# Two vector sums per half become one three-term reduce over the transposed tile

## The chip, the cores and the metric

The kernel runs on one core of a Trainium2 chip. The metric is device time in microseconds for one execution; the times given are those of three runs. The profile is of one further execution of the same program.

## What is computed

The reference has two layers with residuals. The first is a low-rank mixer conditioned on a vector, and the second is an LSTM over 1024 steps whose gates need the hidden state of the step before. Cut to the recurrence, which is what the change touches:

```
xz = jnp.einsum('ntd,dk->ntk', x, Wx) + b
def step(carry, xz_t):
    prev_h, prev_c = carry
    z = xz_t + prev_h @ Wh
    ai, af, ao, ag = jnp.split(z, 4, axis=1)
    i = jax.nn.sigmoid(ai); f = jax.nn.sigmoid(af); o = jax.nn.sigmoid(ao)
    g = jnp.tanh(ag)
    next_c = f * prev_c + i * g
    next_h = o * jnp.tanh(next_c)
    return ((next_h, next_c), next_h)
```

There are 8 sequences (NB), 512 hidden units and so 2048 gate values per sequence and step.

## The kernel before

Time runs in 32 blocks (a hardware loop, `Fori`) of 32 steps that are written out in the loop's body. Each engine has its own copy of the loop and its own order of instructions, written by hand; semaphores that count steps join them. The mixer of a later block and the input projection of the next one are cut into pieces that TensorE does between the recurrent products of each step.

One step goes as follows. The hidden state is kept as two fp16 numbers, a high part and what is left over (`h_st`, 16 columns for each chunk of 128 hidden units: 8 high, 8 rest). TensorE takes these 16 columns as stationary weights and streams the recurrent matrix through them (`recur`, L749): 64 products of 256 columns, in groups of four that lie beside each other in the array, each writing its own band of 32 partitions. The gates are computed in two halves, each with its own PSUM bank (`z_bank`): half 0 holds hidden chunks 0 and 1, half 1 chunks 2 and 3. `z_ps[half]` says that a bank is complete.

VectorE then transposes the bank in 32 by 32 blocks into `zt[half]` (`to_lanes`, L877). In `zt` each of 8 chunks has 32 columns: 8 sums from the high part, 8 from the rest, 16 that are zero. `add_projection` (L882) adds the first 8 to the projected input of the step (`xc`), giving `u`; `add_low` (L887) adds the next 8, giving `z`. ScalarE takes `z` through Tanh (L845, called tanh0 and tanh1 for the halves), makes the output gate (L848), and, when VectorE has made `parts` (L893) and the new cell (L900, cell0 and cell1), takes Tanh of the cell (L851). VectorE multiplies both to the new hidden state (L908, L909) and forms the rest part (L916), which lets TensorE start the next step. Sigmoids are done through Tanh, with the factors folded in.

The two halves are interleaved in VectorE's queue. T0 and T1 are the two transposes, in this order with what follows: T0, u0, z0, T1, parts0, u1, cell0, z1, then the new hidden state of half 0, parts1, and so on. `xc` is a copy that ScalarE makes once per step (`xz_step`, L809) out of `xz`, where the projection of 64 steps lies with the time as innermost dimension, so that one step's values are 64 numbers (256 bytes) apart.

Of the kernel before, what the change touches and what calls it, by code (L numbers as in the profile page):

```python
# [23 lines left out]
def lowrank_mixer_then_lstm(nc, x, cond, base_up, base_down, ln_gamma, ln_beta, W1, bias1,  # L24
# [35 lines left out]
    with ExitStack() as ctx:  # L60
        def sb(name, shape, dt):
            return ctx.enter_context(nc.sbuf_tensor(name, shape, dt))
# [457 lines left out]
        vm = take(2 * BR, NB, TB)  # L520
        y_t = take(P, P)
        y_n = [take(P, D) for _ in range(TT)]
        h_st = sb("h_st", [P, 2, KC, 2 * NB], F16)
        zt = [sb(f"zt{i}", [P, 8, 32], F32) for i in range(2)]
        u = [sb(f"u{i}", [P, 8, NB], F32) for i in range(2)]
        z = [sb(f"z{i}", [P, 8, NB], F32) for i in range(2)]
        gt = [sb(f"gt{i}", [P, 10, NB], F32) for i in range(2)]
        os_ = [sb(f"os{i}", [P, 2, NB], F32) for i in range(2)]
        parts = [sb(f"parts{i}", [P, 4, NB], F32) for i in range(2)]
        cell2 = [g[:, 8:10, :] for g in gt]  # L530
        xc = sb("xc", [P, NCB, NB], F32)
        hc = sb("hc", [P, 2, KC, NB], F32)
        tc = [sb(f"tc{i}", [P, 2, NB], F32) for i in range(2)]

# [3 lines left out]
        state_ok = sem("state_ok")  # L538
        z_ps = pair("z_ps")
        zt_ok = pair("zt_ok")  # L540
        u_ok = pair("u_ok")
        z_ok = pair("z_ok")
        gt_ok = pair("gt_ok")
        parts_ok = pair("parts_ok")
# [50 lines left out]
        with nc.Block() as block:  # L595
# [65 lines left out]
            def _(pe):  # L661
# [81 lines left out]
                def recur(parity, n_half, chunks, start=False, stop=False):  # L743


                    for kb in chunks:
                        for part in range(2):
                            for q in range(KC):
                                mm = nc.tensor.matmul(  # L749
                                    z_bank[n_half][32 * q:32 * q + 2 * NB, 0:256], h_st[:, parity, kb, :],  # L750
                                    wh_v[part][:, kb, :, q, 64 * n_half:64 * n_half + 64],
                                    start=(start and kb == chunks[0] and part == 0),
                                    stop=(stop and kb == chunks[-1] and part == 1), tile_position=(0, 32 * q))
                    return mm
# [28 lines left out]
            @block.scalar  # L783
            def _(act):
                gate_s = act.alloc_register("gate_s")
                proj_s = act.alloc_register("proj_s")
                act.reg_load(gate_s, gate_scale[0:1, 0:1].bitcast(U32))
                act.reg_load(proj_s, w_scale[0:1, 0:1].bitcast(U32))

                def mix(m, s):  # L790
                    for B in (2 * s, 2 * s + 1) if s < 2 else ():
                        act.wait_ge(xT_ps, m * KC + (B + 1))
                        nc.scalar.activation(xT[:, B, :], mix_out(B)[:, 0:TOK], ACT.Copy).then_inc(xT_ok, 1)
                    for lc in range(KC):
                        if s == last_step(MID_AT, lc):
                            act.wait_ge(mid_ps, m * KC + (lc + 1))
                            nc.scalar.activation(midT[:, lc, :], mix_out(5 + lc)[:, 0:TOK], ACT.Gelu).then_inc(mid_ok, 1)

                def take_projection(m, turn):

                    for i in range(2):
                        cb = 2 * turn + i
                        act.wait_ge(proj_ps, m * NCB + (cb + 1))
                        nc.scalar.activation(xz[:, cb, :, bass.ds((m & 1) * TB, TB)],  # L804
                                             proj_bank[i][:, 0:TOK].rearrange("p (b t) -> p b t", t=TB), ACT.Identity,
                                             bias=bias_z[:, cb:cb + 1], scale=proj_s).then_inc(proj_ok, 1)

                def xz_step(pos):
                    nc.scalar.activation(xc[:], xz[:, :, :, bass.ds(pos, 1)].rearrange("p a b t -> p a (b t)"),  # L809
                                         ACT.Copy).then_inc(xc_ok, 1)  # L810

                def take_y(n, k):
                    tt, B = k // KC, k % KC
                    act.wait_ge(y_ps, n * (TT * KC) + (k + 2))
                    if B == 0:
                        act.wait_ge(y_free[tt], n + 1)
                    nc.scalar.activation(y_n[tt].rearrange("a (q B p) -> a B q p", q=KC, B=KC)[:, B],
                                         y_bank[:, 0:P].rearrange("a (q p) -> a q p", q=KC), ACT.Copy,
                                         scale=1.0 / H_SCALE).then_inc(y_ok, 1)

                act.sem_inc(y_ok, 1)
                for s in range(MIX_END):
                    mix(0, s)
                for s in range(TB):
                    mix(1, s)
                    if s % KC == KC - 1:
                        take_projection(0, s // KC)

                with act.Fori(0, NBLK) as n:
                    for s in range(TB):  # L830
                        t = n * TB + s

                        if s > 0:
                            xz_step((n & 1) * TB + s)
                        else:
                            act.wait_ge(h0_in, 1)
                            xz_step((n & 1) * TB)
                        mix(n + 2, s)
                        if s % KC == KC - 1:
                            take_projection(n + 1, s // KC)  # L840
                        if s % KC == 1:
                            take_y(n, s // KC)
                        for half in range(2):
                            act.wait_ge(z_ok[half], t + 1)
                            nc.scalar.activation(gt[half][:, 0:8, :], z[half][:], ACT.Tanh, scale=gate_s).then_inc(gt_ok[half], 1)  # L845

                            act.wait_ge(gt_ok[half], t + 1)
                            nc.scalar.activation(os_[half][:], gt[half][:, 4:6, :], ACT.Copy, bias=0.5 * H_SCALE,  # L848
                                                 scale=0.5 * H_SCALE)
                            act.wait_ge(cell_ok[half], t + 1)  # L850
                            nc.scalar.activation(tc[half][:], cell2[half], ACT.Tanh, scale=0.5).then_inc(tc_ok[half], 1)  # L851
                for k in range(TT * KC):
                    take_y(NBLK, k)

            @block.vector
            def _(dve):
# [17 lines left out]

                def to_lanes(half, t):
                    dve.wait_ge(z_ps[half], t + 1)  # L876
                    nc.vector.transpose(zt[half][:].rearrange("p a b -> p (a b)"),  # L877
                                        z_bank[half][:, 0:256]).then_inc(zt_ok[half], 1)

                def add_projection(half, t):  # L880
                    dve.wait_ge(zt_ok[half], t + 1)
                    nc.vector.tensor_tensor(u[half][:], zt[half][:, :, 0:NB],  # L882
                                            xc[:, 8 * half:8 * half + 8, :], ALU.add).then_inc(u_ok[half], 1)

                def add_low(half, t):
                    dve.wait_ge(u_ok[half], t + 1)
                    nc.vector.tensor_tensor(z[half][:], zt[half][:, :, NB:2 * NB], u[half][:],  # L887
                                            ALU.add).then_inc(z_ok[half], 1)

                def cell_parts(half, t):  # L890

# [20 lines left out]
                def h_rest(half, par, t):  # L912

                    ch = slice(2 * half, 2 * half + 2)
                    dve.wait_ge(h32_ok[half], t + 1)
                    nc.vector.tensor_tensor(h_st[:, 1 - par, ch, NB:2 * NB], hc[:, par, ch, :],  # L916
                                            h_st[:, 1 - par, ch, 0:NB], ALU.subtract).then_inc(h_ok[half], 1)

                nc.vector.memset(h_st[:], 0.0).then_inc(state_ok, 1)
# [18 lines left out]
                with dve.Fori(0, NBLK) as n:  # L938

                    for s in range(TB):  # L940
                        t = n * TB + s
                        par = s & 1
                        mix(n + 2, s)
                        dve.wait_ge(xc_ok, t + 1)
                        dve.wait_ge(hs_ok, t + 1)
                        to_lanes(0, t)
                        add_projection(0, t)
                        add_low(0, t)
                        to_lanes(1, t)
                        cell_parts(0, t)  # L950
                        add_projection(1, t)
                        new_cell(0, t)
                        add_low(1, t)
                        new_h(0, par, t)
                        cell_parts(1, t)
                        h_rest(0, par, t)
                        new_cell(1, t)
                        new_h(1, par, t)
                        h_rest(1, par, t)
# [27 lines left out]
```

## Time and profile before

| | |
|---|---|
| time before, median of 3 runs | 4660.21 us |
| lowest and highest | 4656.77 and 4660.38 us |
| span of the profiled execution (the page gives no other time of it) | 4657.2 us |
| TensorE products busy | 4121.3 us (88%) |
| TensorE weight loads busy | 2855.2 us (61%) |
| VectorE busy | 3071.5 us (66%) |
| ScalarE busy | 2017.2 us (43%) |
| GpSimd busy | 411.5 us (9%) |

The busy shares are averages over the program, and TensorE's counts overlapping products. They do not say which engine is waited for. That is read from the chain of waits and from one step's timeline, in which every instruction stands with its start and its length.

### The profile page before, as it was taken

How to read it: one execution, taken by the hardware profiler on the slowest of the kernel's cores; microseconds unless marked ns; L12 is line 12 of the kernel's file. 1: busy time of each engine (PE TensorE's matmuls, PEld its weight loads, DVE VectorE, ACT ScalarE, POOL GpSimd, SP SyncE). 2: the span in 40 equal slices, each digit the busy share in tenths (PEclk: the TensorE clock that was granted, in tenths of full speed). 3: DMA queues.
4: the chain of work that ended last, by engine and by line, in shares of the span. 5: the costliest groups of instructions: out<-in, count | busy, mean ns of one | idle time of the engine just before them, and what ended most of it. 6: DMA issues, size and time to landing. Idle time of an engine off the chain costs nothing.

```text
span 4657.2 us, 189581 instructions
## 1 busy us (share of the span) xinstructions
PE 4121.3 (88%) x74209; PEld 2855.2 (61%) x74209; DVE 3071.5 (66%) x16731; ACT 2017.2 (43%) x8239; POOL 411.5 (9%) x1373
## 2 busy tenths in 40 slices
PE   4898888898888889888889888889988888988888
PEld 2566666666666666666666666666666666666665
DVE  3276666676666667666667666667666666766666
ACT  0144444444444444444444444444444444444444
POOL 0000000000000000000000000000000000000001
PEclk8999999999999999999999999999999999999999
DMA  9200000000000000000000000000000000000000
GB/s 303 105 10 12 12 5 12 12 12 10 12 12 6 12 12 9 12 12 5 12 12 11 11 12 8 10 12 12 10 12 12 5 12 12 9 12 12 5 12 16
DMA packets 41507, 95.17 MB, mean 20 GB/s; under 512 B 12024, under 2 KB 12024, under 8 KB 39456
## 3 DMA queue, kind: packets, MB, share of 16 engines
q1 hardware_dynamic: 37200, 77.16, 5.6%
q8 instruction: 643, 10.53, 1.0%
q0 software_dynamic: 608, 4.26, 0.4%
q14 instruction: 384, 3.15, 0.2%
q10 hardware_dynamic: 2672, 0.08, 0.0%
HBM read 64.09 MB, written 17.30 MB: 17 GB/s over the span
## 4 chain that ended last, share of the span: by engine, by line
DVE 50%; PE 31%; issue 8%; ACT 7%; DVEq 1%; POOL 0%; POOLq 0%
PE bank L749 26%; DVE zt L877 17%; DVE u L882 7%; ACT tc L851 7%; DVE parts L893 6%; DVE h_st L908 5%; DVE z L887 5%; DVE h_st L916 4%; DVE gt L900 3%; PE bank L731 3%; DVE hc L909 3%; DVEq L876 1%; PE bank L704 1%; PE bank L674 1%; PE bank L682 0%
## 5 line engine op out<-in xcount | busy, mean ns | idle before, releaser
L749 PE MATMUL bank<-wh_hi,h_st 128*16 128x256 f16 x32768 | 1951.4, 276 | 346.7 <-DVE h_st L916 255.8
L749 PE MATMUL bank<-wh_lo,h_st 128*16 128x256 f16 x32768 | 1942.2, 275 | 0.0
L877 DVE STREAM_TRANSPOSE zt<-bank 128x256 f32<-128x256 f32 x2048 | 914.4, 446 | 896.6 <-PE bank L749 896.3
L749 PEld LDWEIGHTS bank<-wh_hi,h_st 128*16 128x16 f16 x32768 | 816.9, 90 | 1073.2 <-DVE h_st L916 992.0
L731 PE MATMUL bank<-arena,wx_l 128*128 (+1 forms) x4224 | 1213.7, 410 | 106.0 <-issue 103.8
L845 ACT ACTIVATE gt<-z 128x64 f32<-128x64 f32 x2048 | 524.7, 256 | 1796.3 <-DVE z L887 1796.3
L731 PEld LDWEIGHTS bank<-arena,wx_l 128*128 128x128 f32 x4224 | 727.6, 191 | 394.4 <-issue 331.4
L749 PEld LDWEIGHTS bank<-wh_lo,h_st 128*16 128x16 f16 x32768 | 816.3, 90 | 64.4
L851 ACT ACTIVATE tc<-gt 128x16 f32<-128x16 f32 x2048 | 441.3, 215 | 462.2 <-DVE gt L900 462.2
L908 DVE TENSOR_TENSOR h_st<-os,tc 128x16 f16<-128x16 f32 x2048 | 360.1, 176 | 398.7 <-ACT tc L851 288.3
L642 POOL COPY arena<-hc 128x32 f32 x1024 | 246.0, 240 | 4011.7 <-DVE hc L909 4011.7
L887 DVE TENSOR_TENSOR z<-zt,u 128x64 f32<-128x64 f32 x2048 | 460.3, 225 | 35.2
L882 DVE TENSOR_TENSOR u<-zt,xc 128x64 f32<-128x64 f32 x2048 | 453.7, 222 | 35.2
L848 ACT ACTIVATE os<-gt 128x16 f32<-128x16 f32 x2048 | 441.3, 216 | 64.5
L809 ACT ACTIVATE xc<-arena 128x128 f32 x1024 | 423.1, 413 | 82.8 <-issue 82.2
L893 DVE SCALAR_TENSOR_TENSOR parts<-gt 128x32 f32<-128x32 f32 x2048 | 392.6, 192 | 0.0
L916 DVE TENSOR_TENSOR h_st<-hc,h_st 128x16 f16<-128x16 f32 x2048 | 352.0, 172 | 35.0
L900 DVE SCALAR_TENSOR_TENSOR gt<-parts 128x16 f32<-128x16 f32 x2048 | 351.9, 172 | 0.0
L909 DVE TENSOR_TENSOR hc<-os,tc 128x16 f32<-128x16 f32 x2048 | 347.0, 169 | 0.0
L692 PE MATMUL bank<-arena,based 128*128 128x256 f32 x1088 | 300.2, 379 | 0.0
L714 PE MATMUL bank<-arena,baseu 128*128 128x256 f32 x1088 | 300.2, 379 | 0.0
L804 ACT ACTIVATE arena<-bank,bias_z 128x256 f32 (+1 forms) x528 | 217.2, 460 | 23.6 <-PE bank L731 23.6
(109 smaller groups left out, 1601.1 us busy)
## 6 DMA issues: line engine op xcount, KB each, us to landing
arena<-in_L_cond_W_dram SPq DMA_DIRECT2D x16, 2048.0 KB, 18.2
arena<-in_x_dram SPq DMA_DIRECT2D x288, 64.0 KB, 1.9
out_dram<-arena SPq DMA_DIRECT2D x264, 64.0 KB, 1.6
arena<-in_L_cond_Wh_dram SPq DMA_DIRECT2D x4, 1024.0 KB, 20.3
arena<-in_L_cond_Wx_dram POOLq DMA_DIRECT2D x4, 1024.0 KB, 20.8
arena<-in_L_cond_W_dram SPq DMA_DIRECT2D x1, 1024.0 KB, 5.8
arena<-in_L_cond_base_up_dram SPq DMA_DIRECT2D x1, 1024.0 KB, 9.0
based<-in_L_cond_base_down_dram SPq DMA_DIRECT2D x4, 256.0 KB, 17.6
```

The lines of the kernel that those rows point to most:

```text
L731: mm = nc.tensor.matmul(proj_bank[i][:, 0:TOK], wx_l[:, kb, 2 * turn + i, :], x2s[:, bass.ds((m & (XS - 1)) * KC + kb, 1), :].rearrange("p ...
L749: mm = nc.tensor.matmul(z_bank[n_half][32 * q:32 * q + 2 * NB, 0:256], h_st[:, parity, kb, :], wh_v[part][:, kb, :, q, 64 * n_half:64 * n_ ...
L845: nc.scalar.activation(gt[half][:, 0:8, :], z[half][:], ACT.Tanh, scale=gate_s).then_inc(gt_ok[half], 1)
L851: nc.scalar.activation(tc[half][:], cell2[half], ACT.Tanh, scale=0.5).then_inc(tc_ok[half], 1)
L877: nc.vector.transpose(zt[half][:].rearrange("p a b -> p (a b)"), z_bank[half][:, 0:256]).then_inc(zt_ok[half], 1)
L882: nc.vector.tensor_tensor(u[half][:], zt[half][:, :, 0:NB], xc[:, 8 * half:8 * half + 8, :], ALU.add).then_inc(u_ok[half], 1)
L887: nc.vector.tensor_tensor(z[half][:], zt[half][:, :, NB:2 * NB], u[half][:], ALU.add).then_inc(z_ok[half], 1)
L893: nc.vector.scalar_tensor_tensor(out=parts[half][:], in0=gt[half][:, 0:4, :], scalar=1.0, in1=gt[half][:, 6:10, :], op0=ALU.add, op1=ALU.m ...
L900: nc.vector.scalar_tensor_tensor(out=cell2[half], in0=parts[half][:, 2:4, :], scalar=0.5, in1=parts[half][:, 0:2, :], op0=ALU.mult, op1=AL ...
L908: nc.vector.tensor_tensor(h_st[:, 1 - par, ch, 0:NB], os_[half][:], tc[half][:], ALU.mult)
L909: nc.vector.tensor_tensor(hc[:, par, ch, :], os_[half][:], tc[half][:], ALU.mult).then_inc(h32_ok[half], 1)
L916: nc.vector.tensor_tensor(h_st[:, 1 - par, ch, NB:2 * NB], hc[:, par, ch, :], h_st[:, 1 - par, ch, 0:NB], ALU.subtract).then_inc(h_ok[half ...
```

## The change

`h_st` gets 24 columns per chunk: 8 high, 8 that stay zero, 8 rest. The rest part thereby lands 16 columns behind the high part in the transposed tile. `zt` gets 48 columns per chunk instead of 32; the transpose writes the first 32 of them, and ScalarE writes the projection of the step into columns 32 to 39, in two copies (one per half) instead of the one into `xc`. High part, rest and projection then stand at columns 0, 16 and 32, and one `tensor_reduce` per half adds the three; `u` and `xc` are gone. Its innermost dimension is the one of the three terms, so it reads numbers that are 16 apart (64 bytes).

```diff
-        h_st = sb("h_st", [P, 2, KC, 2 * NB], F16)
-        zt = [sb(f"zt{i}", [P, 8, 32], F32) for i in range(2)]
-        u = [sb(f"u{i}", [P, 8, NB], F32) for i in range(2)]
+        h_st = sb("h_st", [P, 2, KC, 3 * NB], F16)
+        ZW = 6 * NB
+        zt = [sb(f"zt{i}", [P, 8, ZW], F32) for i in range(2)]
...
-                                    z_bank[n_half][32 * q:32 * q + 2 * NB, 0:256], h_st[:, parity, kb, :],
+                                    z_bank[n_half][32 * q:32 * q + 3 * NB, 0:256], h_st[:, parity, kb, :],
...
                 def xz_step(pos):
-                    nc.scalar.activation(xc[:], xz[:, :, :, bass.ds(pos, 1)].rearrange("p a b t -> p a (b t)"),
-                                         ACT.Copy).then_inc(xc_ok, 1)
+                    for half in range(2):
+                        nc.scalar.activation(zt[half][:, :, 4 * NB:5 * NB],
+                                             xz[:, 8 * half:8 * half + 8, :, bass.ds(pos, 1)].rearrange(
+                                                 "p a b t -> p a (b t)"), ACT.Copy).then_inc(xc_ok, 1)
...
-                def add_projection(half, t):
+                def sum_z(half, t):
                     dve.wait_ge(zt_ok[half], t + 1)
-                    nc.vector.tensor_tensor(u[half][:], zt[half][:, :, 0:NB],
-                                            xc[:, 8 * half:8 * half + 8, :], ALU.add).then_inc(u_ok[half], 1)
-
-                def add_low(half, t):
-                    dve.wait_ge(u_ok[half], t + 1)
-                    nc.vector.tensor_tensor(z[half][:], zt[half][:, :, NB:2 * NB], u[half][:],
-                                            ALU.add).then_inc(z_ok[half], 1)
+                    dve.wait_ge(xc_ok, 2 * t + (half + 1))
+                    nc.vector.tensor_reduce(
+                        z[half][:], zt[half][:].rearrange("p c (i r b) -> p c r b i", i=3, r=2)[:, :, 0], AX_X,
+                        ALU.add).then_inc(z_ok[half], 1)
...
-                        dve.wait_ge(xc_ok, t + 1)
                         dve.wait_ge(hs_ok, t + 1)
                         to_lanes(0, t)
-                        add_projection(0, t)
-                        add_low(0, t)
+                        sum_z(0, t)
                         to_lanes(1, t)
                         cell_parts(0, t)
-                        add_projection(1, t)
+                        sum_z(1, t)
                         new_cell(0, t)
-                        add_low(1, t)
                         new_h(0, par, t)
```

VectorE's instructions at the head of a step before, with the semaphores that each waits for (an instruction takes one wait; a second or third stands in a queue instruction just ahead of it, which is not listed unless it also computes):

```order
L877 STREAM_TRANSPOSE zt0<-bank0 128x256 [waits z_ps0,hs_ok,xc_ok]
L882 TENSOR_TENSOR u0<-zt0,xc 128x64 [waits zt_ok0]
L887 TENSOR_TENSOR z0<-zt0,u0 128x64 [waits u_ok0]
L877 STREAM_TRANSPOSE zt1<-bank1 128x256 [waits z_ps1]
L893 SCALAR_TENSOR_TENSOR parts0<-gt0 128x32 [waits gt_ok0]
L882 TENSOR_TENSOR u1<-zt1,xc 128x64 [waits zt_ok1]
L900 SCALAR_TENSOR_TENSOR gt0<-parts0 128x16 [waits parts_ok0]
L887 TENSOR_TENSOR z1<-zt1,u1 128x64 [waits u_ok1]
```

The same place in the changed kernel, where cell0 is the row of L897:

```order
L877 STREAM_TRANSPOSE zt0<-bank0 128x8x32 [waits z_ps0,hs_ok]
L882 ISA [waits zt_ok0]
L883 TENSOR_REDUCE z0<-zt0 128x64 [waits xc_ok]
L877 STREAM_TRANSPOSE zt1<-bank1 128x8x32 [waits z_ps1]
L890 SCALAR_TENSOR_TENSOR parts0<-gt0 128x32 [waits gt_ok0]
L882 REGISTER_ALU [waits zt_ok1]
L883 TENSOR_REDUCE z1<-zt1 128x64 [waits xc_ok]
L897 SCALAR_TENSOR_TENSOR gt0<-parts0 128x16 [waits parts_ok0]
```

Two sums became one reduce per half. The count that the reduce waits for on `xc_ok` (2t+1 and 2t+2) is computed in a register by an instruction of the queue (`ISA` and `REGISTER_ALU`), and this instruction now carries the wait for the transpose; the reduce itself waits for `xc_ok`. Before cell0 stands the whole reduce of half 1 now, where u1 alone stood ahead of it.

ScalarE at the end of one step and the start of the next, before:

```order
L851 ACTIVATE tc1<-gt1 128x16 [waits cell_ok1]
L809 ISA
L809 ACTIVATE xc<-arena 128x128
L844 REGISTER_ALU
L845 ACTIVATE gt0<-z0 128x64 [waits z_ok0]
```

And in the changed kernel:

```order
L851 ACTIVATE tc1<-gt1 128x16 [waits cell_ok1]
L808 ISA
L808 ACTIVATE zt0<-arena 128x8x8
L808 ISA
L808 ACTIVATE zt1<-arena 128x8x8
L844 REGISTER_ALU
L845 ACTIVATE gt0<-z0 128x64 [waits z_ok0]
```

The one copy of 128 numbers per partition became two of 64, at the same place in ScalarE's order.

## Rows read from the trace of the kernel before

**Rows 1.** The profile's page: its span, and the chain by engine.

```profile
span 4657.2 us, 189581 instructions
...
DVE 50%; PE 31%; issue 8%; ACT 7%; DVEq 1%; POOL 0%; POOLq 0%
```

**Rows 2.** The chain of waits, 2403.8 to 2408.3: start us, us, what.

```profile
2403.88 0.03 issue
2403.90 0.05 DVEq L876
2403.95 0.05 issue
2404.00 0.46 DVE zt L877
```

**Rows 3.** Timeline of VectorE in one step: start us, us, line and operation.

```profile
2404.00 0.45 DVE L877 STREAM_TRANSPOSE zt<-bank 128x256 f32<-128x256 f32 x1 [0.82 <-PE bank L749]
2404.48 0.23 DVE L882 TENSOR_TENSOR u<-zt,xc 128x64 f32<-128x64 f32 x1
2404.74 0.23 DVE L887 TENSOR_TENSOR z<-zt,u 128x64 f32<-128x64 f32 x1
2404.89 0.44 DVE L877 STREAM_TRANSPOSE zt<-bank 128x256 f32<-128x256 f32 x1
2405.29 0.19 DVE L893 SCALAR_TENSOR_TENSOR parts<-gt 128x32 f32<-128x32 f32 x1
2405.40 0.22 DVE L882 TENSOR_TENSOR u<-zt,xc 128x64 f32<-128x64 f32 x1
2405.54 0.17 DVE L900 SCALAR_TENSOR_TENSOR gt<-parts 128x16 f32<-128x16 f32 x1
2405.66 0.22 DVE L887 TENSOR_TENSOR z<-zt,u 128x64 f32<-128x64 f32 x1
...
2408.18 0.45 DVE L877 STREAM_TRANSPOSE zt<-bank 128x256 f32<-128x256 f32 x1 [0.82 <-PE bank L749]
```

**Rows 4.** Timeline of ScalarE around the same step.

```profile
2402.58 0.40 ACT L809 ACTIVATE xc<-arena 128x128 f32 x1
...
2405.00 0.26 ACT L845 ACTIVATE gt<-z 128x64 f32<-128x64 f32 x1 [1.86 <-DVE z L887]
...
2405.74 0.21 ACT L851 ACTIVATE tc<-gt 128x16 f32<-128x16 f32 x1 [0.23 <-DVE gt L900]
2405.91 0.26 ACT L845 ACTIVATE gt<-z 128x64 f32<-128x64 f32 x1
```

**Rows 5.** VectorE's groups by shape: busy us, mean ns, idle before.

```profile
L882 DVE TENSOR_TENSOR u<-zt,xc 128x64 f32<-128x64 f32 x2048 | 453.7, 222 | 35.2
...
L900 DVE SCALAR_TENSOR_TENSOR gt<-parts 128x16 f32<-128x16 f32 x2048 | 351.9, 172 | 0.0
...
L329 DVE TENSOR_REDUCE arena<-arena 128x1 f32<-128x2048 f32 x4 | 8.9, 2280 | 11.9 <-DMA arena<-in_L_cond_Wh_dram 11.9
...
L936 DVE TENSOR_TENSOR arena<-arena,h_z 128x128 f32<-128x128 f32 x1 | 0.4, 414 | 0.9 <-ACT arena L804 0.9
```

**Rows 6.** ScalarE's groups by shape.

```profile
L845 ACT ACTIVATE gt<-z 128x64 f32<-128x64 f32 x2048 | 524.7, 256 | 1796.3 <-DVE z L887 1796.3
L848 ACT ACTIVATE os<-gt 128x16 f32<-128x16 f32 x2048 | 441.3, 216 | 64.5
...
L809 ACT ACTIVATE xc<-arena 128x128 f32 x1024 | 423.1, 413 | 82.8 <-issue 82.2 <-DVE arena L936 0.7
L804 ACT ACTIVATE arena<-bank,bias_z 128x256 f32 x512 | 210.0, 460 | 0.0
```

**Rows 7.** Timeline of VectorE where the loop turns from one block to the next.

```profile
2432.22 0.17 DVE L916 TENSOR_TENSOR h_st<-hc,h_st 128x16 f16<-128x16 f32 x1
2438.50 0.45 DVE L877 STREAM_TRANSPOSE zt<-bank 128x256 f32<-128x256 f32 x1 [6.11 <-PE bank L749]
```

**Rows 8.** Timeline of TensorE's weight loads at the same turn.

```profile
2436.04 0.10 PEld L749 LDWEIGHTS bank<-wh_hi,h_st 128*16 128x16 f16 x4 [0.33 <-issue]
```

**Rows 9.** TensorE's weight loads by shape.

```profile
L749 PEld LDWEIGHTS bank<-wh_hi,h_st 128*16 128x16 f16 x32768 | 816.9, 90 | 1073.2 <-DVE h_st L916 992.0 <-issue 12.4
...
L704 PEld LDWEIGHTS bank<-arena,b_c 128*64 128x64 f32 x272 | 16.5, 136 | 16.7 <-issue 10.6 <-ACT arena L797 1.2
```

More of the change, by code:

```diff
@@ L530, in lowrank_mixer_then_lstm @@
         cell2 = [g[:, 8:10, :] for g in gt]
-        xc = sb("xc", [P, NCB, NB], F32)
         hc = sb("hc", [P, 2, KC, NB], F32)
@@ L540, in lowrank_mixer_then_lstm @@
         zt_ok = pair("zt_ok")
-        u_ok = pair("u_ok")
         z_ok = pair("z_ok")
@@ L876, in to_lanes @@
                     dve.wait_ge(z_ps[half], t + 1)
-                    nc.vector.transpose(zt[half][:].rearrange("p a b -> p (a b)"),
+                    nc.vector.transpose(zt[half][:, :, 0:4 * NB],
                                         z_bank[half][:, 0:256]).then_inc(zt_ok[half], 1)
-                def add_projection(half, t):
+                def sum_z(half, t):
                     dve.wait_ge(zt_ok[half], t + 1)
-                    nc.vector.tensor_tensor(u[half][:], zt[half][:, :, 0:NB],
-                                            xc[:, 8 * half:8 * half + 8, :], ALU.add).then_inc(u_ok[half], 1)
-                def add_low(half, t):
-                    dve.wait_ge(u_ok[half], t + 1)
-                    nc.vector.tensor_tensor(z[half][:], zt[half][:, :, NB:2 * NB], u[half][:],
-                                            ALU.add).then_inc(z_ok[half], 1)
+                    dve.wait_ge(xc_ok, 2 * t + (half + 1))
+                    nc.vector.tensor_reduce(
+                        z[half][:], zt[half][:].rearrange("p c (i r b) -> p c r b i", i=3, r=2)[:, :, 0], AX_X,
+                        ALU.add).then_inc(z_ok[half], 1)
                 def cell_parts(half, t):
@@ L915, in h_rest @@
                     dve.wait_ge(h32_ok[half], t + 1)
-                    nc.vector.tensor_tensor(h_st[:, 1 - par, ch, NB:2 * NB], hc[:, par, ch, :],
+                    nc.vector.tensor_tensor(h_st[:, 1 - par, ch, 2 * NB:3 * NB], hc[:, par, ch, :],
                                             h_st[:, 1 - par, ch, 0:NB], ALU.subtract).then_inc(h_ok[half], 1)
```

## The prediction, made before the changed kernel was run

> **What bounds the kernel now.** I read the chain by engine first: half of the span is VectorE, 31% TensorE and 7% ScalarE [rows 1]. The recurrence is a chain in which one engine waits for the next, so what counts is latency through one step, not anyone's busy share. Second, the timeline of one step. T0 starts at 2404.00 and the next step's at 2408.18 [rows 3]: 4.18 us per step, and each T0 has waited 0.82 us for TensorE's products. So TensorE waits for the new hidden state, and VectorE for the products. Third, the path from T0 on, on both engines: T0 ends at 2404.45, u0 starts 0.03 later, z0 runs from 2404.74 to 2404.97 [rows 3]; tanh0 from 2405.00 to 2405.26 [rows 4]; parts0 at 2405.29, cell0 at 2405.54 [rows 3]; Tanh of cell0 at 2405.74 and tanh1 at 2405.91 [rows 4]. The reader should see three rules in these rows, since all the arithmetic below uses them.
>
> - Data that an instruction waits for costs 0.03 us between the end of the writer and the start of the reader (T0 to u0, z0 to tanh0, tanh0 to parts0).
> - VectorE lets the next instruction start before the last has ended where it doesn't need its result: T1 starts at 2404.89, z0 ends at 2404.97, so 0.08 earlier [rows 3].
> - A wait that stands in a queue instruction of its own is dearer: from the last product to T0 the chain has 0.03 issue, 0.05 in the queue and 0.05 issue [rows 2], 0.13 us instead of 0.03.
>
> tanh1 stands behind the Tanh of cell0 in ScalarE's queue and starts 0.17 after it; z1, ready at 2405.88 [rows 3], is just in time. So the place from which the rest of the step is set is **the start of cell0**. What follows it keeps its distances, and I work out how far the change shifts that start.
>
> **What the change removes and adds, on the path.** Let R be the length of the reduce.
>
> *Half 0.* u0 and z0 go; they took from 2404.48 to 2404.97. The reduce R0 stands behind a queue instruction that works out its count and holds the wait for T0. I price it like the one ahead of T0, 0.13 us [rows 2]: R0 starts at 2404.58, 0.10 later than u0 did. Bounds: 0.03 if the queue work were free, 0.13 by the row. I take 0.13, since the order shows the wait on that instruction.
>
> *T1 and half 1.* T1 starts at the end of R0 less 0.08 and takes 0.44. R1 has the same kind of queue instruction, 0.13 after T1's end: R1 starts at 2404.58 + R − 0.08 + 0.44 + 0.13 = 2405.07 + R. The other limit is parts0, which tanh0 releases: R0's end + 0.03 + 0.26 + 0.03, and R1 0.11 behind it as u1 is now, 2405.01 + R; T1 decides by a little.
>
> *cell0.* It stands behind R1 in the queue, as the order shows, where before only u1 was ahead of it. It starts at 2405.07 + R + R − 0.08 = 2404.99 + 2R, against 2405.54. The shift is **2R − 0.55 us per step**. R counts twice: half 1's reduce delays half 0's cell.
>
> *R.* The trace has no such reduce. VectorE's sums of 64 and of 16 numbers took 222 and 172 ns [rows 5]: 1.04 ns per number and 155 ns fixed. The reduce of 2048 numbers to one took 2280 ns [rows 5], again 155 + 2048 × 1.04: it pays for what it reads, not for what it writes. The new one reads 3 × 64 = 192. At that rate R = 155 + 200 = 355 ns, the lower bound. But its numbers lie 64 bytes apart. Where VectorE reads and writes numbers that are 256 bytes apart, 128 took 414 ns [rows 5]: (414 − 155)/128 = 2.02 ns each, twice the rate. ScalarE shows that reading alone does it: 16 and 64 numbers side by side take 216 and 256 ns, so 0.83 each and 203 fixed; the copy into xc, which reads with the 256-byte step and writes side by side, took 413 for 128, 1.64 each [rows 6]. No row has a 64-byte step. Between the ends I take the double rate, as the nearest rows with a step all show it: R = 155 + 192 × 2.02 = 543 ns. The upper bound adds one slot for each of the 64 results, 67 ns: 610.
>
> With 0.543 the shift is 0.54 us per step.
>
> **What lies beside other work.** ScalarE's two copies: by the row of 1.64 per number and 203 fixed, about 0.31 each against 0.41 for the one. The one starts at 2402.58 [rows 4]; two would end by about 2403.2, and R0 wants them at 2404.58. Where a projection is taken off behind them (two of 0.46 [rows 6]), that ends by about 2404.2, before tanh0 at 2405.00. Hidden; without that cover it would cost 0.2 us in each such step. Weight loads of 24 columns instead of 16: a load of 16 takes 90 ns, one of 64 (in fp32) 136 [rows 9], so about 1 ns per column and 8 ns for the first load of a step, under 8 us in all; I take nothing. The products stream 256 columns as before. T0 had waits on three semaphores and has two, but the one for the products still stands in the queue instruction ahead of it: nothing gained.
>
> *Where the shift is hidden.* Where the loop turns, VectorE is idle for 6.11 us and T0 starts at 2438.50 [rows 7]. The state written by 2432.39 [rows 7] is first used by TensorE at 2436.04, after an idle that ended on "issue" and not on VectorE [rows 8]: several us of cover, so the 31 turns pay nothing. 1024 − 31 = 993 steps pay.
>
> **The sum.** 993 × 0.536 = 532 us on the profiled span of 4657.2, so 5189. The median of the runs is 3.0 us above that span, inside what the runs differ by: I say 5190.
>
> **The rivals.** *B, reading with a 64-byte step is free.* R = 355, the shift 0.16, 993 × 0.16 = 159: 4816 us. For it: the rows with a step have four times this step, and half of the VectorE row's evidence is a write. Against it: ScalarE's row.
>
> *C, no penalty for the step, but a slot for every result.* R = 155 + 256 × 1.04 = 421, the shift 0.29: 4945 us. Nothing in the rows asks for it, since both reduces there write one number.
>
> *D, the reduce costs about as much as a sum (faster).* If it paid for its 64 results alone, R = 222 and the shift −0.11: 4657 − 105 = 4552 us. It decides from R = 275 ns down: below that the kernel gains. Against it stands the reduce of 2048. The Trainium skill bears on this rival: its page "VectorE: DVE Perf Modes", section "Rules for kernel authors", says that in chained VectorE work one should make the count of operations small and not mind the semaphores. By that rule two operations become one per half and the fixed part of 155 ns is saved once per half, while the semaphores cost nothing. The trace agrees that there is a fixed part, but shows 0.10 us more for a wait in the queue, and 128 more numbers to read.
>
> *E, the queue work is free and the step too (no change).* R0 starts at 2404.48 and ends at 2404.835, parts0 at 2405.16, R1 0.11 behind it at 2405.27, cell0 at 2405.545: the shift is nothing, 4660 us. The double rate with free queue work would give a shift of 0.38, 5030 us.
>
> **Chances.** The double rate (with the queue work dear or cheap) 0.62, B 0.22, C 0.05, above 5300 us 0.04, D 0.04, E 0.03. The likeliest case alone reaches from 5030 (queue work free) to 5320 us (R = 610). Leaving out D, E and the top, the range is 4800 to 5300. A change of 0.2%, 9 us, is about what a measurement of this kernel can tell from none: faster 0.04, within 0.2% 0.03, slower 0.93.
>
> **What would show it.** In the changed kernel's profile: the mean of the reduce (543, or 355, or 222 ns); the gap from T0's end to the reduce, 0.13 and not 0.03; cell0 starting 0.46 after R1 and not after parts0; T0 to T0 of 4.71 us within a block; about 6 us of idle before T0 at a turn still, ended by the products; ScalarE's second copy over well ahead of T0. I would be wrong above all if a step of 64 bytes reads at full rate, and in the other direction if a result every third number stalls the reduce.

## The result, and the profile of the changed kernel

The changed kernel takes 4769.13 us (median of 4 runs, 4764.99 to 4771.13) against 4660.3 for the kernel before in the same comparison: a ratio of 1.0234, 95% interval 1.0219 to 1.0248. It is slower, as forecast, by 109 us and not by 530, and lies 31 us below the low end of the range.

The page gives the span, and the groups of the reduce, of ScalarE's two copies and of the wider weight loads (busy us, mean ns, idle before):

```profile
span 4769.4 us, 191629 instructions
...
L747 PEld LDWEIGHTS bank<-wh_hi,h_st 128*24 128x24 f16 x32768 | 841.1, 93 | 1152.3 <-DVE h_st L913 1093.3
...
L883 DVE TENSOR_REDUCE z<-zt 128x64 f32<-128x192 f32 x2048 | 754.1, 368 | 134.2
...
L808 ACT ACTIVATE zt<-arena 128x64 f32 x2048 | 521.1, 300 | 83.5 <-issue 80.6
```

The reduce takes 368 ns, close to the 355 of full rate and far from 543. VectorE's timeline of one step, the place of [rows 3]:

```profile
2407.30 0.45 DVE L877 STREAM_TRANSPOSE zt<-bank 128x256 f32<-128x256 f32 x1 [0.80 <-PE bank L747]
2407.88 0.37 DVE L883 TENSOR_REDUCE z<-zt 128x64 f32<-128x192 f32 x1
2408.16 0.44 DVE L877 STREAM_TRANSPOSE zt<-bank 128x256 f32<-128x256 f32 x1
2408.57 0.19 DVE L890 SCALAR_TENSOR_TENSOR parts<-gt 128x32 f32<-128x32 f32 x1
2408.72 0.37 DVE L883 TENSOR_REDUCE z<-zt 128x64 f32<-128x192 f32 x1
2409.01 0.17 DVE L897 SCALAR_TENSOR_TENSOR gt<-parts 128x16 f32<-128x16 f32 x1
...
2411.58 0.45 DVE L877 STREAM_TRANSPOSE zt<-bank 128x256 f32<-128x256 f32 x1 [0.80 <-PE bank L747]
```

ScalarE's timeline of the same step, against [rows 4]:

```profile
2408.28 0.26 ACT L845 ACTIVATE gt<-z 128x64 f32<-128x64 f32 x1 [1.86 <-DVE z L883]
...
2409.21 0.22 ACT L851 ACTIVATE tc<-gt 128x16 f32<-128x16 f32 x1 [0.43 <-DVE gt L897]
2409.33 0.24 ACT L845 ACTIVATE gt<-z 128x64 f32<-128x64 f32 x1
```

And the chain of waits around both queue instructions, against [rows 2] (`DVEq` is VectorE's queue, `issue` a time in which the engine waits for nothing that the profile shows):

```profile
2407.20 0.03 issue
2407.23 0.02 DVEq L876
2407.25 0.05 issue
2407.30 0.46 DVE zt L877
2407.76 0.03 issue
2407.79 0.05 DVEq L882
2407.83 0.05 issue
2407.88 0.37 DVE z L883
```

Taken from T0's start, in us:

| | before | changed |
|---|---|---|
| u0, or R0, starts | 0.48 | 0.58 |
| z0 ends | 0.97 | 0.95 |
| parts0 starts | 1.29 | 1.27 |
| u1, or R1, starts | 1.40 | 1.42 |
| cell0 starts | 1.54 | 1.71 |
| Tanh of cell0 starts | 1.74 | 1.91 |
| tanh1 starts | 1.91 | 2.03 |
| parts1 starts | 2.20 | 2.34 |
| next T0 starts | 4.18 | 4.28 |

The reader is to see how half 0 gains 0.02 us up to parts0, because the queue instruction of 0.10 eats most of the saved sum, and how cell0, which now stands behind the whole of R1, then starts 0.17 later than before. From cell0 to tanh1 0.05 comes back, but at parts1, the next instruction that the rest of the step hangs on, the shift is 0.14 again. The queue instruction ahead of T0 holds one semaphore instead of two and takes 0.02 instead of 0.05: 0.03 back. Averaged over all steps within the blocks the shift is 0.18 us at cell0, 0.12 at tanh1, 0.14 at parts1 and 0.11 at the next T0 (4.28 against 4.17 from T0 to T0); the 992 such distances give 107 us of the 109 that were measured.

### The profile page after: what moved, and what is told of

The parts are those of the page before. It is cut to its first block, busy times and chain, and to the rows that moved or that the text cites. A ratio compares the mean times of both kernels' runs of the same rounds, so it can differ in the third digit from the quotient of the medians.

```text
span 4769.4 us, 191629 instructions
## 1 busy us (share of the span) xinstructions
PE 4136.1 (87%) x74209; PEld 2908.1 (61%) x74209; DVE 2966.2 (62%) x14683; ACT 2048.8 (43%) x9263; POOL 414.2 (9%) x1373
## 4 chain that ended last, share of the span: by engine, by line
DVE 44%; PE 38%; issue 8%; ACT 5%; DVEq 1%; POOL 0%; ACTq 0%; POOLq 0%
PE bank L747 33%; DVE zt L877 16%; DVE z L883 15%; ACT tc L851 5%; DVE parts L890 4%; DVE h_st L905 4%; PE bank L729 3%; DVE h_st L913 2%; DVE gt L897 2%; DVE hc L906 2%; DVEq L882 1%; PE bank L702 1%; PE bank L672 1%; DVEq L876 0%; PE bank L690 0%
## 5 line engine op out<-in xcount | busy, mean ns | idle before, releaser
L747 PE MATMUL bank<-wh_hi,h_st 128*24 128x256 f16 x32768 | 1957.6, 276 | 442.0 <-DVE h_st L913 420.3
L747 PE MATMUL bank<-wh_lo,h_st 128*24 128x256 f16 x32768 | 1941.6, 275 | 0.0
L747 PEld LDWEIGHTS bank<-wh_hi,h_st 128*24 128x24 f16 x32768 | 841.1, 93 | 1152.3 <-DVE h_st L913 1093.3
L845 ACT ACTIVATE gt<-z 128x64 f32<-128x64 f32 x2048 | 507.8, 248 | 1645.6 <-DVE z L883 1645.6
L747 PEld LDWEIGHTS bank<-wh_lo,h_st 128*24 128x24 f16 x32768 | 844.6, 93 | 44.5
L883 DVE TENSOR_REDUCE z<-zt 128x64 f32<-128x192 f32 x2048 | 754.1, 368 | 134.2
L808 ACT ACTIVATE zt<-arena 128x64 f32 x2048 | 521.1, 300 | 83.5 <-issue 80.6
L897 DVE SCALAR_TENSOR_TENSOR gt<-parts 128x16 f32<-128x16 f32 x2048 | 348.3, 170 | 0.0
L690 PEld LDWEIGHTS bank<-arena,based 128*128 128x128 f32 x1088 | 207.9, 191 | 29.3 <-issue 0.8
```

What stands on the lines that cost most here:

```text
L690: nc.tensor.matmul(mix_out(5 + lc)[:, 0:TOK], based[:, term, lc * P:(lc + 1) * P], xT[:, term, :], start=(term == 0), stop=False)
L747: mm = nc.tensor.matmul(z_bank[n_half][32 * q:32 * q + 3 * NB, 0:256], h_st[:, parity, kb, :], wh_v[part][:, kb, :, q, 64 * n_half:64 * n_ ...
L808: nc.scalar.activation(zt[half][:, :, 4 * NB:5 * NB], xz[:, 8 * half:8 * half + 8, :, bass.ds(pos, 1)].rearrange("p a b t -> p a (b t)"), ...
L883: nc.vector.tensor_reduce(z[half][:], zt[half][:].rearrange("p c (i r b) -> p c r b i", i=3, r=2)[:, :, 0], AX_X, ALU.add).then_inc(z_ok[h ...
L897: nc.vector.scalar_tensor_tensor(out=cell2[half], in0=parts[half][:, 2:4, :], scalar=0.5, in1=parts[half][:, 0:2, :], op0=ALU.mult, op1=AL ...
```

## The experiments

The theory after the result: **the loss is the longer reduce ahead of cell0 and the wait in the queue ahead of each reduce; the step between the numbers costs little here.** The rivals name other places: the step, the queue instruction covered by other work, the 24 columns, the two copies. A kernel that ran once has a time without an interval; the others have one.

**The step, made small.** The reduce adds three neighbouring columns (and so other ones).

```diff
-                        z[half][:], zt[half][:].rearrange("p c (i r b) -> p c r b i", i=3, r=2)[:, :, 0], AX_X,
+                        z[half][:], zt[half][:, :, 0:3 * NB].rearrange("p c (b i) -> p c b i", i=3), AX_X,
```

> The changed kernel, but the reduce adds three neighbouring numbers (4-byte step) instead of three that are 64 bytes apart; so it adds other columns and the gates get other values. Theory 1 (a step of 64 bytes costs VectorE's read nothing, R is set by the 192 numbers read): the reduce stays at 368 ns within 5 and the kernel at 4769 us within 8. Rival (the 13 ns above 355 are the step's): 355 ns, twice 0.013 us in 993 steps, 4743 us. The double rate of the prediction is already gone with the 368 ns.

VectorE's group of the reduce, in this kernel:

```profile
L883 DVE TENSOR_REDUCE z<-zt 128x64 f32<-128x192 f32 x2048 | 722.8, 353 | 133.8
```

353 ns and 4719.1 us, with the kernel before at 4652.1 in this comparison. Theory 1 said 368: it missed, and the rival's 355 holds. The 64-byte step costs 15 ns per reduce; twice per step that is 0.03 us, some 30 us in all. Of the 50 us between this run and the changed kernel, the traces put 37 into the steps within the blocks (4.245 us from T0 to T0 against 4.282) and 11 into the 31 turns of the loop (8.37 against 8.74 each). The turns took 8.2 to 8.7 us in the traces of this study, in no order that follows the changes.

**The step, made large.** 256 bytes, as in the row from which the double rate came; again other columns. Some of these are never written, so `zt` is also set to zero once ahead of the loop.

```diff
-                        z[half][:], zt[half][:].rearrange("p c (i r b) -> p c r b i", i=3, r=2)[:, :, 0], AX_X,
+                        z[half][:], zt[half][:].rearrange("p c w -> p (c w)")[:, 0:24 * NB].rearrange(
+                            "p (i c b) -> p c b i", i=3, c=8), AX_X,
...
```

> The changed kernel, but the reduce's three numbers are 256 bytes apart, as in the row of before from which the double rate was taken; it adds other columns, so the gates get other values. Theory 1 (reading with any step is free on VectorE, and that row's 414 ns came from its write): 368 ns and 4769 us. Rival 2 (a step of 256 bytes halves the rate and one of 64 doesn't): about 368 + 200 = 570 ns, and 2 x 0.2 us in 993 steps, 5165 us.

```profile
L883 DVE TENSOR_REDUCE z<-zt 128x64 f32<-128x192 f32 x2048 | 764.8, 373 | 135.4
```

373 ns and 4762.0 us. The size of the step is not what doubles the cost, and rival 2 falls for the reduce. That the kernel isn't slower than the changed one, though its reduce is 5 ns longer, comes from the turns in its trace (8.16 us against 8.74); the steps within its blocks are 0.01 us longer.

**The same step in a plain sum.** The kernel before, with u added from the projection where it lies; the copy still runs.

```diff
-                                            xc[:, 8 * half:8 * half + 8, :], ALU.add).then_inc(u_ok[half], 1)
+                                            xz[:, 8 * half:8 * half + 8, :, bass.ds(pos, 1)].rearrange(
+                                                "p a b t -> p a (b t)"), ALU.add).then_inc(u_ok[half], 1)
...
```

> The kernel before, but u is added from the projection where it lies (256-byte step) instead of from the copy; ScalarE's copy still runs and is not used. It measures the same step in a plain sum with a dense write. Theory 1: u stays at 222 ns; its address is worked out in a queue instruction that holds the wait, so u0 starts 0.13 behind T0's end and not 0.03, about 0.10 us per step: 4760 us. Rival 2: u takes 64 more cycles, 290 ns, twice on the path, 4890 us.

```profile
L882 DVE TENSOR_TENSOR u<-zt,arena 128x64 f32<-128x64 f32 x2048 | 550.3, 269 | 149.5 <-DVE zt L877 8.0
```

269 ns against 222 [rows 5], 0.73 ns more per number with a dense write, and 4931.6 us. So reading with a step does cost VectorE something, and theory 1 ("reading with any step is free") falls here too. The time is above both forecasts because the queue instruction that works out the address stands ahead of both sums: u0 starts 0.11 us later behind T0's start than before, u1 0.07 later behind parts0's. With 0.047 for each sum that is the 0.28 us per step by which the kernel is slower. Neither theory fits both runs: 256 bytes cost a sum 47 ns for 64 numbers, and a reduce about 20 for 192.

That led to a new theory: in the reduce each group of three stands next to the group before it, so the three places come back at once; in the sum from xz no place comes back. **What costs is a number whose place was not touched shortly before.** Its test puts the three numbers 512 bytes apart and the next three 64 bytes on, so that a place comes back only after 24 numbers (other columns once more):

```diff
-                        z[half][:], zt[half][:].rearrange("p c (i r b) -> p c r b i", i=3, r=2)[:, :, 0], AX_X,
+                        z[half][:], zt[half][:].rearrange("p c w -> p (c w)").rearrange(
+                            "p (i b c) -> p c b i", i=3, b=8)[:, 0:8], AX_X,
...
```

> The changed kernel, but the reduce's three numbers are 512 bytes apart and the next three 64 bytes on, so that it comes back to the neighbourhood of a number only after 24 others; it adds other columns. In the changed kernel and with 256 bytes it comes back after three. If a step is dear only where each number lies in a place not touched shortly before (the sum from xz, 269 ns instead of 222: 0.73 ns more per number), the reduce takes 368 + 192 x 0.73 = about 500 ns, and the kernel 0.26 us more per step, 5030 us. Rival (a reduce of three reads at full rate whatever the step): 370 to 380 ns, 4775 us.

```profile
L883 DVE TENSOR_REDUCE z<-zt 128x64 f32<-128x192 f32 x2048 | 983.8, 480 | 133.9
```

480 ns, 127 more than with neighbours (0.66 per number), and 4988.9 us. The same instruction over as many numbers is 36% longer, close to the forecast of the new theory, and the rival falls. One thing is not separated: the three numbers are also 512 bytes apart here, and no run has that distance with places that come back at once. Against the distance alone speaks the sum from xz, which pays about as much per number (0.73) at 256 bytes, where the reduce that comes back pays about 0.1.

**The queue instruction.** The changed kernel, with the wait for the copies ahead of T0 and one count per step:

```diff
...
                 def sum_z(half, t):
                     dve.wait_ge(zt_ok[half], t + 1)
-                    dve.wait_ge(xc_ok, 2 * t + (half + 1))
...
+                        dve.wait_ge(xc_ok, t + 1)
                         dve.wait_ge(hs_ok, t + 1)
                         to_lanes(0, t)
```

> The changed kernel, but the wait for the projection's copies stands ahead of T0 again (one count per step, given by the second copy), so that each reduce waits for its transpose alone and no queue instruction works out a count. Theory 1 (the queue instruction costs 0.10 us ahead of R0 and about 0.05 ahead of R1, and both are on the path to cell0): R0 0.03 behind T0's end, R1 0.11 behind parts0, cell0 1.56 us behind T0's start instead of 1.71; T0's own queue wait has two semaphores again and costs 0.03 more; net 0.12 us in 993 steps, 4650 us. Rival 3 (the queue instruction is covered, and all of the loss is the longer reduce): 4769 us, or slower by the 0.03.

VectorE's timeline of a step in this kernel:

```profile
2404.49 0.45 DVE L878 STREAM_TRANSPOSE zt<-bank 128x256 f32<-128x256 f32 x1 [0.82 <-PE bank L747]
2404.97 0.37 DVE L883 TENSOR_REDUCE z<-zt 128x64 f32<-128x192 f32 x1
2405.26 0.44 DVE L878 STREAM_TRANSPOSE zt<-bank 128x256 f32<-128x256 f32 x1
2405.66 0.19 DVE L890 SCALAR_TENSOR_TENSOR parts<-gt 128x32 f32<-128x32 f32 x1
2405.77 0.36 DVE L883 TENSOR_REDUCE z<-zt 128x64 f32<-128x192 f32 x1
2406.05 0.17 DVE L897 SCALAR_TENSOR_TENSOR gt<-parts 128x16 f32<-128x16 f32 x1
```

R0 starts 0.03 behind T0's end, R1 0.11 behind parts0, and cell0 1.56 behind T0's start. 4651.0 us, a ratio to the kernel before of 1.0001 (0.9991 to 1.0012). The whole loss is gone with the reduces still there, so rival 3 falls. What remains of the change is then worth nothing either way: the two reduces cancel, as the next run shows.

**The reduce in half 0 alone,** with that wait ahead. `add_projection1` and `add_low1` are half 1's two sums, which read the projection and the rest from `zt`:

```diff
...
                         sum_z(0, t)
                         to_lanes(1, t)
                         cell_parts(0, t)
-                        sum_z(1, t)
+                        add_projection1(t)
                         new_cell(0, t)
+                        add_low1(t)
```

> The one-sided version: half 0 keeps the reduce, half 1 goes back to two sums, and the wait for the copies stands ahead of T0 as in the run with the wait ahead. If the loss comes from the reduce of half 1 standing ahead of cell0 and taking longer than u1 (0.36 against 0.22), then half 0 gains its 0.11 from one operation less and half 1 pays nothing: u1 starts at 1.28 us behind T0, cell0 at 1.42, z1 ends at 1.76, tanh1 starts at 1.79 where before it started at 1.91. About 0.115 us per step under the kernel before, 4540 us. Rival (the reduce itself gains nothing in either half, since 192 numbers are read for 128): same as before, 4650 to 4660 us.

```profile
2402.33 0.45 DVE L880 STREAM_TRANSPOSE zt<-bank 128x256 f32<-128x256 f32 x1 [0.82 <-PE bank L749]
2402.81 0.37 DVE L885 TENSOR_REDUCE z<-zt 128x64 f32<-128x192 f32 x1
2403.10 0.44 DVE L880 STREAM_TRANSPOSE zt<-bank 128x256 f32<-128x256 f32 x1
2403.50 0.19 DVE L902 SCALAR_TENSOR_TENSOR parts<-gt 128x32 f32<-128x32 f32 x1
2403.61 0.22 DVE L891 TENSOR_TENSOR u<-zt 128x64 f32<-128x64 f32 x1
2403.75 0.17 DVE L909 SCALAR_TENSOR_TENSOR gt<-parts 128x16 f32<-128x16 f32 x1
```

cell0 starts 1.42 us behind T0's start, 0.12 earlier than before and 0.14 earlier than with both reduces. 4554.0 us, a ratio of 0.9777 (0.9764 to 0.9791). The reduce is a gain where its result is waited for next, and a loss where the other half's work queues behind it. The time is 14 us above the forecast. In the trace the usual step is 0.105 us shorter than before and not 0.115, and two of the 32 steps of each block are longer by 0.36 and 0.12 us, 15 us in all. In the second, TensorE's other work runs into the recurrent products; what lengthens the first was not found out.

**The wait ahead of T0.** The kernel before, with the two waits that are long fulfilled in a queue instruction of their own:

```diff
                         dve.wait_ge(xc_ok, t + 1)
                         dve.wait_ge(hs_ok, t + 1)
+                        dve.sem_inc(pace["dve"], 1)
                         to_lanes(0, t)
```

> The kernel before, with its waits for the copy and for GpSimd's copy taken in a queue instruction of their own ahead of the wait for the products, so that T0 itself waits for the products alone. If a wait in a queue instruction costs its 0.10 us wherever the data come last, T0 starts 0.03 behind the products' signal and not 0.124: 0.096 us in each step, 4560 us. Rival (the 0.13 is the time from a product's end to VectorE, whatever holds the wait): same, 4655 us.

The chain in this kernel at T0, with no piece of the queue left in it:

```profile
2406.23 0.02 issue
2406.25 0.46 DVE zt L877
```

4557.5 us, a ratio of 0.978 (0.9767 to 0.9794). The rival, that 0.13 us is simply the way from a product to VectorE, falls. Nothing is computed differently; the semaphore that comes last only moved from the queue instruction to the transpose.

**Both.** The last two edits together.

> Both together: the reduce in half 0 alone and T0 waiting for the products alone. Both act at different places of one chain, so they add up: 0.21 us per step under the kernel before, 4445 us. Rival: TensorE's other work between the products of two steps becomes the bound as the step gets shorter, and the time stays above 4500 us.

4449.6 us, a ratio of 0.9557 (0.9544 to 0.957): 208 us under the kernel before and about 320 under the changed one, which was measured in another comparison. The two gains, 104 and 101 us, add up, and TensorE's other work does not become the bound of the usual step. In one step of each block it does: there the first recurrent product starts 2.87 us behind T0 instead of 2.42, and the step takes 4.19 us instead of 3.97, 7 us in all. It is the fastest kernel of the study.

**Parts that were taken as free.** The 24 columns alone in the kernel before, and the two copies alone:

```diff
-        h_st = sb("h_st", [P, 2, KC, 2 * NB], F16)
+        h_st = sb("h_st", [P, 2, KC, 3 * NB], F16)
...
```

> The kernel before with the 24 columns of h_st alone (the sums read columns 0 and 16 of the transposed tile). The prediction took nothing for them, with a bound of 8 us. The changed kernel's weight loads last 93 ns against 90; once per step on the path that is 3 us: 4660 us. Rival 4 (the wider loads slow each group of four products): 0.003 us in each of 16 groups, 0.05 us per step, 4710 us.

```diff
-                    nc.scalar.activation(xc[:], xz[:, :, :, bass.ds(pos, 1)].rearrange("p a b t -> p a (b t)"),
-                                         ACT.Copy).then_inc(xc_ok, 1)
+                    for half in range(2):
+                        copy = nc.scalar.activation(xc[:, 8 * half:8 * half + 8, :],
+                                                    xz[:, 8 * half:8 * half + 8, :, bass.ds(pos, 1)].rearrange(
+                                                        "p a b t -> p a (b t)"), ACT.Copy)
+                    copy.then_inc(xc_ok, 1)
```

> The kernel before with the copy into xc done as two copies of half the size, one count after the second. The prediction took it as hidden, since the second ends about 0.8 us before T0: same as before, 4660 us. Rival 5 (ScalarE's longer queue reaches into the steps that also take a projection off): 0.2 us in every fourth step, 50 us more.

4662.5 and 4664.9 us against 4662.5 for the kernel before: ratios of 1.0001 (0.9992 to 1.0011) and 1.0004 (0.9995 to 1.0014). Both are free within 0.15%, and rivals 4 and 5 fall. The loads take 92 to 93 ns instead of 90, and the time does not show it.

## Why the prediction was wrong, step by step

**The step that failed is the size of R**: "Between the ends I take the double rate, as the nearest rows with a step all show it". R is 368 ns, not 543. Twice 0.175 us in 993 steps are 348 us of the 421 by which the forecast was too high. The rows were read rightly as numbers and wrongly as a rule. Both have numbers 256 bytes apart of which none comes back; the reduce comes back to its three places in every group. The runs with 353, 368, 373 and 480 ns for 192 numbers each show it, and even the 480 lie under 543. The Trainium skill has a rule on this, page "SBUF — State Buffer", section "Specifications (TRN2)": lines of 16 bytes, full bandwidth from two hits per line on, and a price for each crossing to a new line. Read as a rule on neighbouring reads it would have made every read of this reduce dear, and the trace disagrees (368 against 353). Read as a count of hits while the line is near, it fits: four hits per line within twelve reads at 64 bytes, and one hit per pass at 480 ns.

**The second miss is smaller: that everything behind cell0 keeps its distance.** I had tanh1 waiting for its turn behind the Tanh of cell0, 0.17 us. In the changed kernel R1 ends at 2409.09, long before, and tanh1 starts 0.12 behind. So 0.12 is the queue's distance, and before it was z1, ending at 2405.88 [rows 3], that held tanh1 to 2405.91 [rows 4]. That gives tanh1 0.05 us back, but not all of it reaches the rest of the step. VectorE's rows of `hc` for half 0 (the new hidden state in fp32, called hc0) and of parts1, before:

```profile
2406.08 0.17 DVE L909 TENSOR_TENSOR hc<-os,tc 128x16 f32<-128x16 f32 x1
2406.20 0.19 DVE L893 SCALAR_TENSOR_TENSOR parts<-gt 128x32 f32<-128x32 f32 x1
```

And in the changed kernel:

```profile
2409.55 0.17 DVE L906 TENSOR_TENSOR hc<-os,tc 128x16 f32<-128x16 f32 x1
2409.64 0.18 DVE L890 SCALAR_TENSOR_TENSOR parts<-gt 128x32 f32<-128x32 f32 x1
```

Before, parts1 waited for tanh1, which ended at 2406.17 [rows 4]. In the changed kernel tanh1 ends at 2409.57, and parts1 starts 0.09 behind the start of hc0, later than the 0.03 behind tanh1 would be: it stands in VectorE's queue. Averaged over the steps within the blocks 0.04 us is left, some 40 us. "Just in time" was the sign: where two causes end within 0.03 us of each other, the later one has to be found, not chosen.

**The third: the wait ahead of T0.** I took it as unchanged; with one semaphore less it is 0.03 shorter, some 30 us. The three misses together, 348, 40 and 30 us, are the 421 but for 3. Rival B (4816 us) had nearly the right R, 355 against 368, and 0.22 of the chances. With 26 us more for R and these two taken off it comes to about 4772 us.

**What held.** The price of a wait in a queue instruction: R0 starts 0.13 behind T0's end, as taken from [rows 2], and taking the wait away brought it to 0.03. That R counts twice because cell0 stands behind R1: with half 1's reduce gone, cell0 starts at 1.42. The direction rests on these two, since 368 ns is above the 275 from which the change loses. The columns and the copies cost nothing. The turn of the loop still hides the longer step: VectorE's last instruction ahead of one, and T0 behind it, in the changed kernel:

```profile
2491.95 0.17 DVE L913 TENSOR_TENSOR h_st<-hc,h_st 128x16 f16<-128x16 f32 x1
2497.15 0.45 DVE L877 STREAM_TRANSPOSE zt<-bank 128x256 f32<-128x256 f32 x1 [5.02 <-PE bank L747]
```

5.02 us of idle remain there, ended by the products (5.3 us on average over the 31 turns, before and in the changed kernel). Rivals C and D fall with the 353 ns of the reduce over neighbours: neither a slot per result nor a price by results. Rival E falls with the 0.13; where the queue work was taken away, the time was E's, no change.

The rule on counting operations and not semaphores (the Trainium skill, "VectorE: DVE Perf Modes", "Rules for kernel authors") is half borne out. One operation less was worth 0.12 us at cell0 in half 0, where its result was waited for. But a wait was not free where it fell to a queue instruction and its data came last: having T0 itself carry the wait for the products was worth 101 us.

The range failed at the low end, by 31 us, since it took rival B with all of its other steps as they stood and left no room below it for the two distances that gave time back.

## What to carry to other kernels

On a latency chain, price an instruction twice: once for the one that waits for its result, and once for whatever stands behind it in its engine's queue; a fused operation that reads more may help the first and hurt the second. Look at which semaphore each instruction itself carries, and let it be the one that comes last: where that wait fell to a queue instruction instead, it cost 0.10 us here ahead of T0 and R0, and 0.04 ahead of R1, where earlier work covered part of it. A row with a stride was a price for its own order of access here, not for the stride.

## What the runs showed of the hardware that was not expected

- A reduce of 192 fp32 numbers took 353 ns over neighbours, 368 with steps of 64 bytes and 373 with 256, where the places came back at once, and 480 where they came back after 24 numbers.
- A sum of 64 numbers with one operand read 256 bytes apart took 269 ns instead of 222.
- A queue instruction that only waits took 0.02 us for one semaphore and 0.05 for two; one that works out a count and waits took 0.04 to 0.05. Each is followed by another 0.05 before the engine starts.
- ScalarE's next instruction started 0.12 us behind a Tanh of 16 numbers that itself lasted 0.22.
